# Attention's division moved from the last stage into the experts' tiles, on compacted sums

## The edit

At the end of attention the sums' rows of `ctxT` go to memory; they come back with each row spread over the 16 partitions of its head (`over`), and the rows of values are moved next to each other (`sums`, 8 tiles of 128 x 1024, one for each batch and half of the width). From the experts' tile 14 on, VectorE does one step of 128 x 512 after each tile's own work: two reciprocals, then two multiplications for each of the 8 tiles of `sums`, then 16 additions of the bias to `x`. The last stage projects straight from `sums`: it has no transposition, reciprocal, normalisation or bias of its own.

```diff
+    def close_up(sp, m):
+        b, dh = m // 2, m % 2
+        if m >= 2:
+            sp.wait_ge(sums_set, 2 * (m - 1))
+        heads = scratch["sums"][b][8 * dh:8 * (dh + 1)].rearrange("(g a) t -> g a t", a=1).to_broadcast([8, HD, S])
+        sp.dma_start(over[m % 2], heads).then_inc(over_in[m % 2], 16)
+        if m >= 1:
+            sp.wait_ge(sums_in, 16 * 8 * m)
+        for g in range(8):
+            sp.dma_start(sums[m][HD * g:HD * (g + 1), :], keep["ctxT"][32 * (g % 4):32 * (g % 4) + HD, 2 * m + g // 4, :]).then_inc(sums_in, 16)
+
+    def normalise(dve, k):
+        m, j = k // HALVES, k % HALVES
+        half = slice(CH * (j % 2), CH * (j % 2 + 1))
+        if j < 2:
+            dve.wait_ge(over_in[m % 2], 16 * (m // 2 + 1))
+            dve.reciprocal(over[m % 2][:, half], over[m % 2][:, half]).then_inc(over_set, 1)
+        else:
+            dve.wait_ge(sums_in, 16 * 8 * (m + 1))
+            dve.wait_ge(over_set, 2 * m + 2)
+            dve.tensor_tensor(sums[m][:, half], sums[m][:, half], over[m % 2][:, half], ALU.mult).then_inc(sums_set, 1)
+
+    def with_bias(dve, n):
+        x, bias = last_weights["x"][:, 2 * n:2 * n + 2, :], ...
+        dve.tensor_tensor(x, x, bias, ALU.add).then_inc(bias_set, 1)
...
             if s + 2 < NST:
                 weights(s + 2)
+            k = s - FIRST_SUMS
+            if 0 <= k < HALVES * 2 * B:
+                normalise(dve, k)
+            elif 0 <= k - HALVES * 2 * B < NT // 2:
+                with_bias(dve, k - HALVES * 2 * B)
...
         def project_pair(n):
-            pe.wait_ge(ctxnT_ready, n + 1)
...
-                    last = pe.matmul(proj[:, n % 2, D * t:D * (t + 1)], ctxnT[:, n % 2, t, P * dh:P * (dh + 1)], w_o[:, dh],
+                    last = pe.matmul(proj[:, n % 2, D * t:D * (t + 1)], sums[2 * b + dh][:, P * (2 * p + t):P * (2 * p + t + 1)], w_o[:, dh],
```

More of the change, by code:

```diff
@@ L1126, in experts @@
     tp, gu, yp = keep["spsum"], keep["gu"], keep["yp"]
+    in_last_vals = Room(keep["vals"][B - 1].rearrange("p t q h w -> p (t q h w)"))
+    over = [in_last_vals([P, S]) for _ in range(2)]
+    third_probs = Room(keep["probs"][:, 2].rearrange("p h c -> p (h c)"))
+    sums = [third_probs([P, S])] + [keep["ctxT"][:, 2 * m] for m in range(2 * B - 1)]
+    sums_out, sums_in, over_set, sums_set, bias_set = sem("sums_out"), sem("sums_in"), sem("over_set"), sem("sums_set"), sem("bias_set")
+    over_in = [sem(f"over_in{i}") for i in range(2)]
+    HALVES = 4
+    FIRST_SUMS = 14
     y_out = [sem(f"y_out{i}") for i in range(RR)]
@@ L1131, in experts @@
     yp_ready, y_ready = sem("yp_ready"), sem("y_ready")
-    done = {"y_out": y_out, "xT_ready": xT_ready, "hT_ready": hT_ready, "y_ready": y_ready, "yp_ready": yp_ready, "w_ready": w_ready, "tp": tp, "gu": gu, "ctx_taken": attention["ctx_taken"]}
+    done = {"y_out": y_out, "xT_ready": xT_ready, "hT_ready": hT_ready, "y_ready": y_ready, "yp_ready": yp_ready, "w_ready": w_ready, "tp": tp, "gu": gu, "sums": sums, "sums_set": sums_set, "bias_set": bias_set}
     def on_sync(sp):
@@ L1142, in on_sync @@
             sp.dma_start(last_weights["x"][:, g:g + KT], x_rows[:, g:g + KT, :]).then_inc(last_weights["x_in"], 16)
+        sp.wait_ge(attention["ctx_taken"], 1 + 2 * B * NQ)
+        for b in range(B):
+            for h in range(4):
+                sp.dma_start(scratch["sums"][b].rearrange("(q h) t -> h q t", h=4)[h:h + 1],
+                             keep["ctxT"][32 * h + HD:32 * h + HD + 1, NQ * b:NQ * (b + 1), :]).then_inc(sums_out, 16)
+        sp.wait_ge(sums_out, 16 * 4 * B)
+        for m in range(2 * B):
+            close_up(sp, m)
+    def close_up(sp, m):
[19 more added lines that the diff above has]
+    def with_bias(dve, n):
+        x, bias = last_weights["x"][:, 2 * n:2 * n + 2, :], last_weights["bias"][:, :].rearrange("p (a d) -> p a d", a=1).to_broadcast([P, 2, D])
+        dve.wait_ge(last_weights["in"], 32)
+        dve.wait_ge(last_weights["x_in"], 16 * (NT // KT))
+        dve.tensor_tensor(x, x, bias, ALU.add).then_inc(bias_set, 1)
     def on_gpsimd(pool):
@@ L1272, in combine @@
     LOADS = 3
-    w_o, bias, w_in = last_weights["w_o"], last_weights["bias"], last_weights["in"]
-    xr, x_in = last_weights["x"], last_weights["x_in"]
+    w_o, w_in, xr = last_weights["w_o"], last_weights["in"], last_weights["x"]
     wts = done_w([P, YR, 2, 2])
-    inv = done_w([P, 2, NH])
-    ctxn = done_w([P, 2, NH, HD])
-    ctxnT = done_w([P, 2, 2, D])
     yk = done_w([P, YR, 2, 2, D])
@@ L1281, in combine @@
     y01 = done_stacks([P, 2, 2, D])
-    xb = done_stacks([P, 2, 2, D])
     acc = done_stacks([P, AR, 2, D])
     done = done_stacks([P, 2, 2, D])
-    sumsT = keep["sumsT"]
-    backT, proj = before["tp"], before["gu"]
+    proj, sums = before["gu"], before["sums"]
     loaded = [sem(f"loaded{i}") for i in range(YR)]
     out_done = [sem(f"out_done{i}") for i in range(2)]
-    sumsT_ready, inv_ready, norm_ready = sem("sumsT_ready"), sem("inv_ready"), sem("norm_ready")
-    backT_ready, ctxnT_ready, proj_ready = sem("backT_ready"), sem("ctxnT_ready"), sem("proj_ready")
-    xb_ready, yw_ready, y01_ready = sem("xb_ready"), sem("yw_ready"), sem("y01_ready")
+    proj_ready = sem("proj_ready")
+    yw_ready, y01_ready = sem("yw_ready"), sem("y01_ready")
     acc_ready, pair_done, passed = sem("acc_ready"), sem("pair_done"), sem("passed5")
@@ L1319, in on_gpsimd @@
     def on_gpsimd(pool):
-        pool.wait_ge(w_in, 32)
-        pool.wait_ge(x_in, 16 * (NT // KT))
         pool.wait_ge(before["yp_ready"], NST)
[L1324 to L1327, removed]
         def both_rows(n):
@@ L1333, in both_rows, with project_pair @@
             pool.tensor_tensor(flat(y01[:, n % 2]), flat(yw[:, n % 2, 0]), flat(yw[:, n % 2, 1]), ALU.add).then_inc(y01_ready, 1)
[L1335 to L1339, removed]
+        for n in range(NP):
+            both_rows(n)
     def on_tensor(pe):
         pe.wait_ge(w_in, 32)
-        pe.wait_ge(before["ctx_taken"], 1 + 2 * B * NQ)
-        def turn(n):
+        pe.wait_ge(before["hT_ready"], NST)
+        pe.wait_ge(before["sums_set"], 2 * 2 * B)
+        def project_pair(n):
             b, p = n // (KT // 2), n % (KT // 2)
[L1347 to L1362, removed]
-            pe.wait_ge(ctxnT_ready, n + 1)
             if n >= 2:
@@ L1367, in project_pair @@
                 for dh in range(DH):
-                    last = pe.matmul(proj[:, n % 2, D * t:D * (t + 1)], ctxnT[:, n % 2, t, P * dh:P * (dh + 1)], w_o[:, dh],
+                    last = pe.matmul(proj[:, n % 2, D * t:D * (t + 1)], sums[2 * b + dh][:, P * (2 * p + t):P * (2 * p + t + 1)], w_o[:, dh],
                                      start=dh == 0, stop=dh == DH - 1)
             last.then_inc(proj_ready, 1)
-        turn(0)
-        pe.wait_ge(before["xT_ready"], NST)
-        pe.wait_ge(before["hT_ready"], NST)
         for n in range(NP):
[L1376 to L1381, removed]
-    def on_scalar(act):
[L1384 to L1388, removed]
+            project_pair(n)
+    def on_scalar(act):
         def weighted_rows(n):
@@ L1397, in weighted_rows @@
             last.then_inc(yw_ready, 1)
[L1399 to L1403, removed]
+        for n in range(NP):
+            weighted_rows(n)
     def on_vector(dve):
         dve.wait_ge(w_in, 32)
[L1408 to L1419, removed]
         def total_up(n):
             dve.wait_ge(proj_ready, n + 1)
-            dve.wait_ge(xb_ready, n + 1)
+            dve.wait_ge(before["bias_set"], n + 1)
             if n >= AR:
                 dve.wait_ge(pair_done, n - AR + 1)
-            dve.tensor_tensor(flat(acc[:, n % AR]), proj[:, n % 2], flat(xb[:, n % 2]), ALU.add).then_inc(acc_ready, 1)
+            dve.tensor_tensor(flat(acc[:, n % AR]), proj[:, n % 2], flat(xr[:, 2 * n:2 * n + 2, :]), ALU.add).then_inc(acc_ready, 1)
         def with_rows(n):
@@ L1433, in with_rows @@
             dve.tensor_tensor(flat(done[:, n % 2]), flat(y01[:, n % 2]), flat(acc[:, n % AR]), ALU.add).then_inc(pair_done, 1)
[L1435 to L1445, removed]
+        for n in range(NP + LAG):
+            if n < NP:
+                total_up(n)
+            if n >= LAG:
+                with_rows(n - LAG)
     return {"sync": on_sync, "gpsimd": on_gpsimd, "scalar": on_scalar, "vector": on_vector, "tensor": on_tensor}
@@ L1475, in build @@
             "map": nc.dram_tensor("slot_map", [NST * P, 2], I32).ap(),
+            "sums": nc.dram_tensor("head_sums", [B, NH, S], F32).ap(),
             "y": nc.dram_tensor("expert_rows", [2 * TOK + NST * P, D], F32).ap(),
@@ L1494, in build @@
         keep["spsum"], keep["cpsum"] = banks[:, 4:7], banks[:, 7]
-        keep["gu"], keep["yp"], keep["sumsT"] = banks[:, 0:2], banks[:, 2:4], banks[:, 6:8]
+        keep["gu"], keep["yp"] = banks[:, 0:2], banks[:, 2:4]
         second_probs = Room(keep["probs"][:, 1].rearrange("p h c -> p (h c)"))
```

## The computation

```python
x = L0_attn_x                                    # (4, 1024, 256)
xn = _layernorm(x)
...
w = jax.nn.softmax(scores, axis=-1)              # the division by the sum of exponentials
ctx = jnp.einsum('bhqk,bhkd->bqhd', w, v).reshape(b, s, e)
attn = ctx @ Wo + bo
...
activation = jax.nn.gelu(gate_out[:, 0, :]) * gate_out[:, 1, :]
expert_outputs = jax.lax.ragged_dot(activation, linear, group_sizes=tokens_per_expert)
...
out = jnp.einsum('blkd,blk->bld', out, combine_weights)
return x + attn + out
```

## Baseline

| what | value |
|---|---|
| median of 3 runs | 846.55 us (843.01 to 847.06) |
| the profiled execution | 843.9 us, span 842.2 us |
| busy share of the span | PE 93%, DVE 65%, ACT 59%, POOL 51% |
| transfers in the last stage, per pair | two loads of 256 KB, one store of 256 KB |
| 800 to 805 us | PE 5.00 us busy, POOL 4.92, DVE 4.38, transfers at 0.87 |
| the chain that ended last, largest lines | L1071 16%, L1051 15%, L1233 15% |

### Its profile

The page is one execution under the profiler, slowest core; times in us unless marked ns, Lnnn a source line. Parts: engine busy times, 40 slices in busy tenths (PEclk is TensorE's granted clock), DMA queues, the critical chain, the costliest instruction groups (busy, mean ns, idle before and its releaser), DMA issues.

```text
span 842.2 us, 18003 instructions
## 1 busy us (share of the span) xinstructions
PE 782.3 (93%) x6316; PEld 482.9 (57%) x6316; DVE 547.1 (65%) x1454; ACT 494.2 (59%) x1064; POOL 431.0 (51%) x560
## 2 busy tenths in 40 slices
PE   4998998999999999999999999889989999989896
PEld 2554544444444444444444444358978888979795
DVE  3435878999999988888888888113333333333487
ACT  1644446778787777777777777863233223333475
POOL 6744533222232445644465432436766666666697
PEclk9998999999999999999999999999999999999999
DMA  8785757476643566347653630045222222222586
GB/s 196 238 186 187 199 153 134 66 89 78 77 57 49 77 77 102 67 66 97 82 82 67 84 102 3 18 145 191 91 76 82 84 90 87 82 76 83 158 261 202
DMA packets 72689, 91.32 MB, mean 108 GB/s; under 512 B 15900, under 2 KB 53404, under 8 KB 72540
## 3 DMA queue, kind: packets, MB, share of 16 engines
q1 hardware_dynamic: 63736, 71.48, 42.1%
q0 software_dynamic: 8864, 18.69, 7.1%
HBM read 59.30 MB, written 30.42 MB: 107 GB/s over the span
## 4 chain that ended last, share of the span: by engine, by line
PE 73%; ACT 4%; issue 2%; DVE 2%; DMA 1%; POOL 1%; another core or an unknown queue 0%; DVEq 0%; POOLq 0%
PE banks L1071 16%; PE banks L1051 15%; PE banks L1233 15%; PE banks L727 12%; PE banks L1242 7%; ACT probs L1001 3%; PE banks L1368 3%; PE banks L1175 2%; PE banks L1351 2%; PE banks L1358 1%; DMA stacks<-xn_rows,places 1%; DVE junk L689 1%; DVE probs L1219 0%; ACT probs L1191 0%
## 5 line engine op out<-in xcount | busy, mean ns | idle before, releaser
L689 DVE CUSTOM_DVE_ANT_0 junk<-banks,mask 128x128 bf16<-128x128 f32 (+7 forms) x512 | 359.3, 753 | 59.8 <-issue 48.0
L1001 ACT ACTIVATE probs<-banks 128x512 f32<-128x512 f32 x576 | 310.5, 608 | 99.5 <-PE banks L1051 95.2
L1051 PE MATMUL banks<-stacks 105*128 105x512 bf16 (+3 forms) x768 | 198.6, 328 | 9.1 <-issue 5.4
L727 PE MATMUL banks<-stacks 102*128 102x512 bf16 (+3 forms) x768 | 172.5, 326 | 0.9 <-DVE maxima L689 0.7
L802 POOL TENSOR_SCALAR_AFFINE_SELECT probs<-probs 128x512 f32<-128x512 f32 x128 | 80.1, 644 | 105.5 <-ACT probs L1001 102.6
L1219 DVE TENSOR_TENSOR probs<-banks,probs 128x256 f32<-128x256 f32 x71 | 30.1, 424 | 151.8 <-ACT probs L1191 121.9
L1051 PEld LDWEIGHTS banks<-stacks 105*128 105x128 bf16 x768 | 65.6, 97 | 102.2 <-ACT probs L1001 39.4
L1071 PE MATMUL banks<-probs,ctxT 128*17 128x256 f32 (+2 forms) x1920 | 114.4, 360 | 2.0 <-DVE banks L984 1.1
L727 PEld LDWEIGHTS banks<-stacks 102*128 102x128 bf16 x768 | 69.3, 97 | 70.5 <-DVE maxima L689 12.2
L1153 POOL DMA_INDIRECT expert_rows<-stacks,places x71 | 76.8, 1082 | 60.9 <-ACT stacks L1196 45.8
L1191 ACT ACTIVATE probs<-banks 128x256 f32<-128x256 f32 x71 | 27.4, 385 | 116.0 <-PE banks L1233 79.9
(11 more groups left out here) (128 smaller groups left out, 850.9 us busy)
## 6 DMA issues: line engine op xcount, KB each, us to landing
stacks<-qk_parts SPq DMA_DIRECT2D x192, 128.0 KB
qk_parts<-ctxT SPq DMA_DIRECT2D x32, 384.0 KB, 3.2
w_gu<-expert_rows SPq DMA_DIRECT2D x32, 256.0 KB, 3.1
w_gu<-in_x SPq DMA_DIRECT2D x8, 512.0 KB, 6.2
xn_rows<-probs SPq DMA_DIRECT2D x8, 512.0 KB, 6.1
w_gu<-in_w_gu SPq DMA_DIRECT2D x8, 512.0 KB
stacks<-in_x SPq DMA_DIRECT2D x4, 1024.0 KB
out<-stacks SPq DMA_DIRECT2D x16, 256.0 KB, 2.2
```

What stands on the lines that cost most here:

```text
L689: last = dve.tensor_tensor_reduce(junk[:, n % RING, c:c + w], mpsum[:, slot, c:c + w], keep["mask"][:, S - w:S], 1.0, 3 * NEG, ALU.add, AL ...
L727: last = pe.matmul(mpsum[:, slot, at + c:at + e], qs[hq][0:R_MAX, h, qt * P:(qt + 1) * P], ks[hq][0:R_MAX, h, c:e], start=True, stop=True)
L1001: act.activation(probs[:, u % PRING, h], score_bank(("S", n, h)), ACT.Exp, scale=SCALE).then_inc(exp_done, 1)
L1051: last = pe.matmul(score_bank(("S", n, h))[:, c:c + w], ks[hq][:, h, kt * P:(kt + 1) * P], qs[hq][:, h, q0:q0 + w], start=True, stop=True)
```

## On the chip

Change in run time: +1.6%.

The changed kernel took 856.54 us (median of 10 runs, 853.17 to 862.3), the kernel before 843.62 us beside it. The ratio is 1.0156, with a 95% interval of 1.0129 to 1.0184: about 13 us slower.

The account below looks back on a forecast made before the run. TensorE was taken to pace the experts' stage, with VectorE's new work not hidden, and transfers to bind the last stage: 846.5 + 32 - 8 = 870 us, range 860 to 880 us.

Parts of the forecast that it names:

- 32 us lost on VectorE: Experts' stage: reciprocals and multiplications lengthen four tiles from 11.5 to 15.5 us; over 8 such groups the stage grows 32 us.
- 8 us gained in the last stage: Last stage: transfers bind, 12.6 MB at 259 to 273 GB/s need 48.6 to 46 us; end near 834 instead of 842.2.
- what the change adds is on VectorE: Experts' loop: the change's added cost is placed on VectorE, 32 us; bias tiles (2.15 us) stay hidden.
- The step on VectorE: Experts' loop: a tile holds VectorE 5.6 us with a reciprocal, 2.15 us with a multiplication; buffers one tile deep cannot hide that.
- The reciprocal of 512 columns: VectorE, experts' loop: 219 ns for 16 elements plus 8 ns for each of 496 more gives 4.2 us.
- The 0.33 us ahead of each weight copy: Experts' tiles: VectorE's wait of 0.33 us, counted with product 0.42 us and weight copy 0.69 us as 1.44 us per tile.
- The pace of before: Experts' stage: TensorE sets the pace, 2.87 us a tile, 11.5 us for four, leaving VectorE 1.4 us per tile.
- The strongest way to the other side: VectorE, experts' loop: reciprocal runs like the multiplication (0.7 us), work hides under TensorE, time 838 us; chance of faster 0.07.

## Review

### Why the prediction was wrong

The prediction had the kernel slower by some 23 us (870 us): 32 us lost on VectorE, 8 us gained in the last stage. It was measured 13 us slower. The direction held by luck: the loss of 32 us on VectorE, which gave it, was close to nothing, and the loss that was measured came from transfers that have no term in the sum.

**The main cause, which the sum left out: the compacting transfers.** They share the DMA engines with the gathers that feed the experts' tiles. The change spreads the sums of exponentials (8 transfers of 512 KB) and moves rows of values next to each other (64 transfers of 64 KB) while these tiles run. In two stretches of the stage the transfers' share rose from 0.28 and 0.25 to 0.66. Eight gathers, nearly all issued just after a spread, then had their rows used only 7.7 to 9.2 us after the issue, where the kernel before had used rows after 3.3 to 5.9 us without a wait. TensorE's wait for gathered rows rose from 1.1 to 23.0 us, and the experts' stage ended 23.2 us later. With all these transfers left out and VectorE's work kept, that wait was 3.6 us, the stage ended 19.3 us earlier than after the change, and the kernel took 0.9889 of the time before. With the whole change and the gathers issued eight tiles ahead instead of six, the wait was gone and the ratio fell from 1.0156 to 0.9973. Some 8 us by which the stage then still ended later than without the transfers stay open. The prediction says that what the change adds is on VectorE: the transfers, which stand in the diff, are put at nothing without a reason.

The Trainium skill, "DMA: Bandwidth & Descriptors", section "Issuing engines are not separate DMA queues", states that DMAs started by SyncE, ScalarE or GpSimd run on the same 16 DMA engines and interleave. The trace agrees: SyncE's transfers and GpSimd's gathers are on different queues, which took 48.0% and 30.7% of the time of the same 16 engines from 586 to 598 us, and a gather issued at 587.09 us landed 9.05 us later.

**The step on VectorE: four tiles take 15.5 us instead of 11.5 us, and the stage grows by 32 us.** This term of the sum failed as well. Three of its numbers were off.

- The reciprocal of 512 columns was put at 4.2 us from instructions of 16 and 32 columns; it took 3.35 us. Two short forms of different sources (one from PSUM, one from SBUF) do not give a slope that holds at 512.
- The 0.33 us ahead of each weight copy was counted as VectorE's time in full. When VectorE runs without a break it is not there, as its timeline in the kernel after shows (product and weight copy lie between the rows):

```profile
612.42 3.35 DVE L1179 RECIPROCAL last_vals<-last_vals 128x512 f32<-128x512 f32 x1
...
616.56 3.34 DVE L1179 RECIPROCAL last_vals<-last_vals 128x512 f32<-128x512 f32 x1
...
620.71 0.67 DVE L1183 TENSOR_TENSOR probs<-probs,last_vals 128x512 f32<-128x512 f32 x1
...
622.24 0.68 DVE L1183 TENSOR_TENSOR probs<-probs,last_vals 128x512 f32<-128x512 f32 x1
```

  A tile ending in a reciprocal takes 4.15 us (616.56 to 620.71), one ending in a multiplication 1.53 us: four tiles need 11.4 us.
- The pace of before was read from two neighbouring tiles (2.87 us, so 11.5 us for four). Over tiles 14 to 46, into which the change puts the divisions, it was 103.93 us for 32, which is 13.0 us for four: every so often a tile came later. VectorE's 11.4 us for four tiles fit into 13.0 us.

So the work that was to cost 32 us was nearly hidden. Without the transfers, those 32 tiles took 1.7 us more than before and the whole stage ended 3.9 us later. With the transfers kept and the reciprocals cut to 16 columns, the kernel was no faster (ratio 1.0193, with the whole change 1.0156).

The Trainium skill, "VectorE: DVE Perf Modes", section "First, the fixed hardware budget", says that a reciprocal is an iterated division with a repeat count of 8 in VectorE's pipe. No run here shows that count; what the trace shows is the time, 3345 ns against 685 ns for a multiplication of the same 512 columns, a factor of 4.9.

**The last stage held.** "8 us gained, the transfers bind it" was the forecast; 9.7 us were gained (56.7 to 47.0 us from the first load). ScalarE, which scales the loaded rows, waited for loads:

```profile
L1402 ACT ACTIVATE stacks<-w_gu 128x256 f32<-128x256 f32 x64 | 27.2, 496 | 17.1 <-DMA w_gu<-weight 17.1
```

The transfers' share was 0.91 to 1.08 in the stretches from 820 to 845 us, at 277 to 342 GB/s, above the 259 to 273 GB/s assumed; that fits the rest of the gain, but no run tests it. From 806 us on, 35% of the chain that ended last is loads and stores and 32% SyncE's issuing of them, and no run tells these two limits apart.

**The strongest way to the other side** was named as a reciprocal as fast as a multiplication, with everything hidden and 838 us. The reciprocal was slow, and its work was hidden all the same; without the transfers the kernel did end on that side, at 838.53 us beside 849.41 us for the kernel before.

### What to carry to other kernels

When work is moved off the engines by means of transfers, give each transfer a place in time and ask whose landing it will delay: small gathers that arrive just in time suffered here, and two more tiles of lead (ratio 0.9973) were worth as much as leaving out the spreads (0.9963) or the row moves (0.9987). Read such a lead in us from issue to use, not in tiles. Take the slack of an engine from a long stretch of the stage (time of 32 tiles divided by 32), not from two good neighbours. Take the cost of an operation from a row near its size.

### What the runs showed that was not expected

- Cutting the long reciprocals did not help: ratio 1.0193 (1.0152 to 1.0235) against 1.0156 (1.0129 to 1.0184) for the whole change. As long as the gathers were late, VectorE's 53.5 us of division cost nothing that could be measured.
- With only the spreads the experts' stage ended 8.4 us later than with none of the transfers of sums, with only the row moves 5.1 us later, but with both 19.3 us later.
- Waiting cost more than the wait: after 3.58 us of idling before 596.19 us, TensorE's granted clock was 0.85 in the stretch from 590 to 600 us, between its levels of 1.2 and 2.4 GHz. The next 16 matmuls of the gate and up product took 3.31 us, where 16 such matmuls took 1.95 us in the kernel before at a clock of 1.00. Over the stage the tiles' gate, up and down matmuls took 7.2 us more than before (221.3 against 214.1 us), the wait for rows 21.9 us more, and the wait for VectorE 5.5 us less: together 23.6 us, close to the 23.2 us by which the stage ended later.
